# Four slots for the transposed routing weights, and the first two transfers out ahead of the first return

### Which function is being tuned?

```python
shared_out = silu(xf @ sw1) * (xf @ sw3) @ sw2
s = sigmoid(xf @ router_w.T)
_, topk_idx = top_k(s + router_bias, 2)
s_sel = take_along_axis(s, topk_idx, axis=1)
gates = s_sel / (s_sel.sum(axis=1, keepdims=True) + 1e-9)
comb = einsum('nke,nk->ne', one_hot(topk_idx, 8), gates)      # tokens x 8 experts
h = gelu(einsum('nd,edh->neh', xf, ew1))
y = einsum('neh,ehd->ned', h, ew2)
return shared_out + einsum('ned,ne->nd', y, comb)
```

### Which lines change?

combT has four slots (COMBS = 4) instead of two, with a semaphore for each, and a copy waits for the transfer four groups back. The second transfer out is issued ahead of the first return.

```diff
-        combT = sb("combT", [EXPERTS, 2, GW], scope=dense)
+        combT = sb("combT", [EXPERTS, COMBS, GW], scope=dense)
...
-        e_st, e_bc = (sem("e_st0"), sem("e_st1")), (sem("e_bc0"), sem("e_bc1"))
+        e_st, e_bc = tuple(sem(f"e_st{k}") for k in range(COMBS)), (sem("e_bc0"), sem("e_bc1"))
...
             act.wait_ge(e_cT, g + 1)
-            if g >= 2:
-                act.wait_ge(e_st[g % 2], 16 * (g // 2))
-            act.activation(combT[:, g % 2, :], PS[0:EXPERTS, g % 2, :], ACT.Copy).then_inc(e_cTs, 1)
+            if g >= COMBS:
+                act.wait_ge(e_st[g % COMBS], 16 * (g // COMBS))
+            act.activation(combT[:, g % COMBS, :], PS[0:EXPERTS, g % 2, :], ACT.Copy).then_inc(e_cTs, 1)
...
                 wait_apart(sp, e_cTs, g + 1)
-                sp.dma_start(spread[g, :, :], combT[:, g % 2, :]).then_inc(e_st[g % 2], 16)
+                sp.dma_start(spread[g, :, :], combT[:, g % COMBS, :]).then_inc(e_st[g % COMBS], 16)
...
-                wait_apart(sp, e_st[g % 2], 16 * (g // 2 + 1))
+                wait_apart(sp, e_st[g % COMBS], 16 * (g // COMBS + 1))
...
             out(0)
+            out(1)
             back(0)
-            out(1)
             back(1)
             for g in range(2, NG):
                 out(g)
```

More of the change, by code:

```diff
@@ L148, in build @@
         prep.close()
+        COMBS = 4
         dense = ExitStack()
```

### What did one profiled run look like?

One profiled execution on the slowest core, in us unless ns is written; L12 is line 12 of the kernel. 1 busy time (PEld: TensorE's weight loads), 2 busy tenths in 40 slices (PEclk: granted clock), 3 DMA queues, 4 the chain that ended last, 5 costly groups with the idle time before them and its releaser, 6 DMA issues.

```text
span 4036.9 us, 163488 instructions
## 1 busy us (share of the span) xinstructions
PE 3826.9 (95%) x66536; PEld 2767.2 (69%) x66728; DVE 3094.2 (77%) x3907; ACT 2558.3 (63%) x3786; POOL 2078.3 (51%) x2046
## 2 busy tenths in 40 slices
PE   6889997759999999999999999999999999999998
PEld 3774445536777777777777777777777777777776
DVE  4774448858788888888888888888888888888885
ACT  3225343336677777777777777777777777777775
POOL 0000000036666666666666666666666666666664
PEclk9999999989999999999999999999999999999999
DMA  2000220002222322223232222322232222322222
GB/s 98 0 0 0 85 84 0 0 27 65 64 67 69 79 71 64 69 66 79 68 74 67 62 73 73 74 66 62 66 86 72 62 62 68 88 68 62 67 68 63
DMA packets 150269, 246.24 MB, mean 61 GB/s; under 512 B 36352, under 2 KB 45312, under 8 KB 148800
## 3 DMA queue, kind: packets, MB, share of 16 engines
q1 hardware_dynamic: 150208, 245.41, 23.6%
HBM read 41.72 MB, written 2.23 MB: 11 GB/s over the span
## 4 chain that ended last, share of the span: by engine, by line
PE 87%; DVE 4%; issue 3%; ACT 2%; SPq 1%; POOL 1%; DMA 1%; DVEq 0%; POOLq 0%; ACTq 0%; PEldq 0%
PE PS L982 23%; PE PS L1019 12%; PE PS L1069 9%; PE PS L1081 8%; PE PS L1054 6%; PE PS L1343 3%; PE PS L1327 3%; PE PS L1335 2%; PE PS L421 2%; PE PS L1047 2%; PE PS L443 2%; PE PS L1320 1%; PE PS L431 1%; PE PS L768 1%; PE PS L758 1%
## 5 line engine op out<-in xcount | busy, mean ns | idle before, releaser
L982 PE MATMUL PS<-Wqkv,xt 128*128 128x512 f32 x2304 | 1087.5, 594 | 26.4 <-DVE wmask L1823 22.5
L1220 DVE TENSOR_TENSOR m<-PS,ropel 128x1024 f32<-128x1024 f32 x768 | 903.0, 1217 | 201.5 <-ACT sqk L1092 188.9
L1270 POOL TENSOR_TENSOR m<-m 128x512 f32<-128x512 f32 x384 | 488.7, 1273 | 609.9 <-DVE m L1220 609.6
L1277 POOL TENSOR_TENSOR m<-m,rqk 128x1024 f32<-128x1024 f32 x384 | 726.3, 1902 | 86.6 <-POOL xt L1263 51.8
L982 PEld LDWEIGHTS PS<-Wqkv,xt 128*128 128x128 f32 x2304 | 400.6, 191 | 311.1 <-issue 282.7
L1271 POOL TENSOR_TENSOR m<-m 128x512 f32<-128x512 f32 x384 | 487.9, 1271 | 0.0
L1210 DVE TENSOR_REDUCE ss<-sqk 128x16 f32<-128x1024 f32 x384 | 448.6, 1209 | 0.0
L1019 PEld LDWEIGHTS PS<-ident,m 128*128 128x128 f32 x3072 | 351.8, 141 | 117.5 <-issue 100.6
L1069 PE MATMUL PS<-pT,Vp 64*64 64x32 f32 x24576 | 399.5, 220 | 10.0 <-issue 8.3
L1069 PEld LDWEIGHTS PS<-pT,Vp 64*64 64x64 f32 x24576 | 380.2, 135 | 35.1 <-issue 11.8
L1019 PE MATMUL PS<-ident,m 128*128 128x128 f32 x3072 | 385.9, 274 | 12.7 <-POOL m L1277 11.9
(11 more groups left out here) (220 smaller groups left out, 6463.1 us busy)
## 6 DMA issues: line engine op xcount, KB each, us to landing
Vp<-vst SPq DMA_DIRECT2D x1152, 128.0 KB
Vp<-vst SPq DMA_DIRECT2D x768, 64.0 KB
weight<-spread SPq DMA_DIRECT2D x8, 2048.0 KB, 7.1
Wqkv<-in_Wqkv SPq DMA_DIRECT2D x18, 512.0 KB, 5.0
Wo<-in_Wo SPq DMA_DIRECT2D x24, 128.0 KB, 2.8
X<-in_xT SPq DMA_DIRECT2D x1, 2048.0 KB, 8.7
out_xT<-X SPq DMA_DIRECT2D x8, 256.0 KB, 2.1
W<-in_W SPq DMA_DIRECT2D x6, 341.0 KB, 2.8
```

The costliest lines, as they stand in the source:

```text
L982: mm = pe.matmul(PS[:, bank + j, :], x, Wqkv[:, c0:c0 + GW], start=True, stop=True)
L1220: ins = dve.tensor_tensor(heads(product[:, k, :], DH), heads(two_banks((BQ, BK)[k]), DH), table, ALU.mult)
L1270: pool.tensor_tensor(r[:, :, 0:mid], r[:, :, 0:mid], w[:, :, mid:DH], ALU.add)
L1277: pool.tensor_tensor(r, r, rqk[:, half, k * HEADS:(k + 1) * HEADS].unsqueeze(2).broadcast_to([P, HEADS, DH]), ALU.mult).then_inc((t_rotq, ...
```

### How long did it take before?

| what | value |
|---|---|
| time, median of 3 | 4039.33 us |
| the profiled execution: its time, its span | 4038.72 us, 4036.9 us |
| TensorE busy | 3826.9 us, 95% of the span |
| VectorE, ScalarE, GpSimd busy | 3094.2, 2558.3, 2078.3 us |
| granted TensorE clock, mean | 0.989 of full |
| ScalarE waiting in front of the copies for transfers out | 12.0 us, 3 times |
| a pair of 128x512 matmuls of the shared expert, as a rule | 1.02 us |
| the 64 expert items | 465.8 to 572.9 us |

### What happened to the run time?

New time over old: 0.9982, so close to no change.

| | before | after |
|---|---|---|
| time, median of 17 runs each | 4038.92 us | 4031.84 us |
| time, lowest to highest | 4035.41 to 4042.2 us | 4027.12 to 4036.09 us |
| the profiled execution's span | 4036.9 us | 4030.3 us |
| ScalarE waiting for transfers out in front of the copies | 12.0 us, 3 times | 4.4 us, once |

The ratio of the times is 0.9982, with a 95% interval of 0.9975 to 0.9989: 7.1 us won by the medians. The forecast was 4034.3 us.

What follows compares the result with a forecast made beforehand. TensorE would bound the stretch at 438 to 464 us if fed, but ScalarE's copies wait for transfers out. 4.6 to 6.1 us won, less up to 1.3 us for the clock, gave about 5.0 us: 4034.3 us, between 4031.2 and 4037.7.

Steps and rivals of the forecast that it cites:

- Copies 2 to 5 would wait for no transfer: ScalarE's copies into combT: with both first transfers out ahead of both returns, copies 2 to 5 wait for nothing.
- Copies 6 and 7 would wait, behind both returns, until 454.0 to 455.5 us: Reused slots 2 and 3: their transfers land 7.03 us after 441.40, plus 5.6 to 7 us for the second return.
- The last product of the shared expert would follow copy 6 by 2.3 us: Two copies, item 14's Silu and product bring the last shared product to 456.3 to 457.8, from 462.38: 4.6 to 6.1 us won.
- Up to 1.3 us would be lost to TensorE's lower clock after some 3 us of idle: TensorE, idle some 3 us before item 14, may come back at the lower clock: up to 1.3 us off the gain.
- At most 8.4 us could be won: Without a queue for transfers out, items 12 to 15 follow at pace, last product at about 454: 4030.9 us bounds the gain.
- A transfer out waits because it stands behind the returns in their queue: The 16 KB transfer issued at 441.86, behind the 2 MB return issued at 441.40, released ScalarE only at 448.43.
- The way to a slower end: Two returns in flight slow each other, copy 6 waits to about 460, nothing won, cold restart costs 1.3 us: 4040.6 us.

### Why was the prediction right, and where it was off?

The time was forecast at 4034.3 us and came out at 4031.84 us, inside the range of 4031.2 to 4037.7; the gain was put at 5.0 us and measured 7.1 us by the medians.

The shared expert's work comes in 16 items, 0 to 15, each ending in a product on VectorE and its matmuls; ScalarE's copies, the transfers out (16 KB each) and the returns (2 MB each) are numbered by their group of tokens, 0 to 7. The distances are those of the profiles, one of each kernel.

**Main cause.** ScalarE's copies of the routing weights into combT waited for earlier 16 KB transfers out, which landed only after the 2 MB returns issued ahead of them, and the shared expert's Silus stand behind those copies in program order. With four slots and the first two transfers out ahead of both returns, these waits fell from 12.0 us to 4.4 us, and the first product of the expert loop came 20.55 us after the product of item 10, where it had been 27.27 us: 6.7 us won. The loop itself took 106.4 us in both, and the phase behind it ended 6.9 us earlier. This is shown by the traces, and by a kernel in which transfers 2 and 3 also go ahead of the second return: there no copy waits for a transfer, and the stretch is 19.77 us.

**What slots and order each do.** Each was forecast only as part of the whole. In the profiles the order alone wins nothing of this stretch (27.27 us), four slots alone win 2.4 us (24.85 us), and both together 6.7. The times are too scattered to tell these kernels apart: against before, the order alone has a ratio of 0.9994 (0.9985 to 1.0004), the slots alone 0.9986 (0.9976 to 0.9996), the whole 0.9982 (0.9975 to 0.9989). The parts do not add up, and TensorE's clock is the main reason. With either part alone TensorE stands idle (5.09 and 3.93 us) and comes back at a granted clock of 0.50, the level of 1.2 GHz: this gives back 2.2 us with the order alone and 1.7 us with the slots alone. With both parts the last idle is 1.33 us and the clock stays at 1.00.

**Copies 2 to 5 would wait for no transfer.** Right: each pair has 0.70 us of idle before it, for its transposes.

**Copies 6 and 7 would wait, behind both returns, until 454.0 to 455.5 us.** The step was right and its size wrong: it was 453.08. The forecast let the second return add 5.6 to 7 us to the first one's 7.03, as if most of the second return's start and completion came on top; for the 5.6 it named no row. It added 4.8 us (11.84 from the issue of the first return, less 7.03). In the kernel before, where the second return was issued only at 448.43, behind the landing of the first, the next transfer out landed 7.19 us after that issue; here the second was issued from 441.7 on, with the first in flight, and the trace has the two landing 4.9 us apart, at about 448.1 and 453.0. The reading that only the second return's data were left to pay fits the rate: 2 MB at the 430 GB/s of the row below are 4.9 us, an estimate. The Trainium skill, in "DMA: Bandwidth & Descriptors", "Anatomy of one DMA — SWDGE (gpsimd) path", splits a transfer into about 2.0 us of fixed cost and bytes at 436 GB/s; this is for a transfer issued another way than here. An estimate by it gives 4.8 us for the data of 2 MB, and the trace agrees, with 4.8 us added.

**The last product of the shared expert would follow copy 6 by 2.3 us.** It followed by 2.16 us (455.24 less 453.08).

**Up to 1.3 us would be lost to TensorE's lower clock after some 3 us of idle.** This did not happen. TensorE had the up-projections of item 15 to run until 454.06, and stood idle for 1.33 us only. This follows from the early landing: at the middle of the forecast, 1.7 us later, the idle would have been the forecast's 3 us (an estimate). With the slots alone the landing came later and the idle was 3.93 us, and there the clock did cost 1.7 us. So the 2.1 us by which the gain was under-forecast hang on this one size: the last product (455.24, 7.1 us earlier than before) came 1.8 us ahead of the forecast's middle of 457.05, and the 0.3 us that the forecast took off its own middle for the clock were not lost. That the time still fell inside its range is owed in part to the width of that range: the landing lay 0.9 us outside its own.

**At most 8.4 us could be won.** This bound was 0.9 us too high. It counted one step too few with transposes: in the kernel in which no copy waits for a transfer, item 15 comes 16.38 us after item 10, in four steps of 3.45 and one of 2.58, and 23.87 less 16.38 is 7.5 us. The whole change reaches 7.0 of them at item 15.

**A transfer out waits because it stands behind the returns in their queue.** Half right. With two slots as before, and the transfers out issued on ScalarE's own queue instead, transfer 2 still took 5.3 us, until about when the first return landed, but did not wait for the second; transfer 4 took 4.6 us, until about when the second landed. In the one queue transfer 2 waited for both (11.84 us after the first return's issue). So one queue's order makes a transfer wait for every return ahead of it, and a queue of its own shortened this to roughly the one under way. The stretch from the product of item 10 to the first expert product took 23.72 us there, of which 1.6 us went to TensorE's lower clock and 1.0 us to ScalarE's issuing of the transfers between its copies. The Trainium skill, in "DMA: Bandwidth & Descriptors", "Queues, rings and completion order", says that queues share the same 16 engines, which take turns between them, and that a completion increment lands only after the engine's earlier writes of all queues. The trace agrees in that the transfer waited although its own queue held no return, and in that it did not wait for the second return. Which of the two set the 5.3 us was not tested.

**The way to a slower end** (the two returns slow each other until about 460 us) did not occur: the two moved at 430 GB/s in the stretch from 446 to 450 us, as this row of the kernel after shows (TensorE clock, DMA share and GB/s are its last three numbers).

```profile
446.00:450.00 4.00, 4.00 (x18) 2.08 (x17) 1.30 (x2) 1.58 (x3) 0.00 (x0) 1.00 1.01 430
```

### What carries over to other kernels?

A small transfer whose completion frees a buffer is worth as much as the large ones issued ahead of it: look at what is in flight when it is issued, and either put it first or give its buffer enough slots to outlast the large ones; here, by the traces, the order alone won nothing of the stretch, the slots alone 2.4 us, and both 6.7. Charge the full latency once for large transfers issued back to back, and each further one by its data (the second 2 MB return added 4.8 us here, where one issued by itself took some 7). When a wait is shortened but not removed, look at the granted clock behind it: a partial remedy can lose its gain to the lower clock, and this costs time only where no further wait hides it.

### What did the runs show that was not expected?

- A 16 KB transfer on a queue that held no large transfer took 5.3 us to release its waiter while two 2 MB returns were in flight on the other queue; with nothing ahead of it the first transfer out let its return be issued 1.54 us later (439.70 to 441.24).
- Where the order alone was changed, the 2.2 us by which the last wait ended earlier vanished into the clock: the eight transposes after 5.09 us of idle took 1.86 us, and the pair of 128x512 matmuls behind them 1.91 us, where such a pair takes 1.02 us at the full clock, and the transposes 1.04.
- With the transfers out on their own queue, TensorE's clock fell behind an idle of 1.99 us: four matmuls took 2.70 us and the next six 3.75, where they take 1.98 and 2.74 at the full clock. In the kernel before, it did not fall behind an idle of 2.39 us, where the eight transposes took 1.07 us.
